# One block for two graph-attention stages, with the second stage's first scores ahead of the first stage's last context

### Which function is being tuned?

```python
# x: 128 graphs x 128 nodes x 384; adj: 128 x 128 per graph, zeros and ones
h = relu(layernorm(x))
# first stage, layers l = 0, 1
u_left  = einsum(h, h @ W_left[l].T) / sqrt(384)
u_right = einsum(h, h @ W_right[l].T) / sqrt(384)
u = u_left * upper_and_diagonal(adj) + u_right * transpose(strict_upper(adj))
e = exp(u) * adj
ctx = (e / (sum(e) + 1e-10)) @ (h @ W_lin[l].T + b_lin[l])
h = relu((ctx - mean) / (std_unbiased + 1e-3) * ln_a[l] + ln_b[l])
x = x + h                                   # after layer 1
# second stage
h = relu(layernorm(x))
p = softmax(h @ h.T / sqrt(384)) * adj
attn = p / (sum(p) + 1e-10)
ctx = strict_upper(attn) @ (h @ W_left.T + b_left) + diag(attn) * (h @ W_self.T + b_self) \
    + strict_lower(attn) @ (h @ W_right.T + b_right)
out = x + relu((ctx - mean) / sqrt(var + 1e-12) * gamma + beta)
```

### What does the change do?

Both stages share one block, and semaphores (`tensor_done`, `scalar_done`, `vector_done`, `gpsimd_done`, `split_done`) stand where the end of the first block stood. TensorE leaves the first stage's last context out of its list there and makes it in the second stage, behind the scores of t = 0 and ahead of its first values. ScalarE and VectorE split the three transposed chunks that those scores read (`turned`, `turned_low`) earlier in the last stretch of the first stage. The centring of the last group (`tail_c`) goes from VectorE to ScalarE, GpSimd forms its scale and bias (`tail_inverse`) ahead of the masks, plus `b1` (`tail_plus_b`) goes from t = 1 to t = 0, and the residual goes to an earlier place in t = 1. In the last group, the two steps `q` of each variance go to ScalarE (`square`), and the order of the last steps and of two stores is changed.

```diff
...
             n, use = q_table[job]
             return pq[n], q_full[n], q_empty[n], use
+        last_turned, last_context = bank_of("ht", A, groups, KC - 1), bank_of("ctx", B, LAST, G - 1)
+        kept["tensor_done"] = (last_context[1], last_context[3])
+        kept["scalar_done"] = (last_context[2], last_context[3])
+        kept["vector_done"] = (last_turned[2], last_turned[3])
+        kept["gpsimd_done"] = (val_lo_ready[B], G * groups)
+        kept["split_done"] = (w_ready, 8 + KC)
         def norms(n, g):
...
                     values(s, g, parts)
                 elif step == "scores":
                     scores(s, g)
+                elif step == "context":
+                    context(s, g)
                 else:
-                    context(s, g)
+                    kept["last_context"] = lambda: context(B, LAST)
         @block.scalar
         def _(act):
...
             last_e_high(0)
             turned(A, groups, (0,))
             last_e_high(1)
+            turned(A, groups, (1,))
             val_high(B, LAST, (1,))
-            turned(A, groups, (1,))
-            val_high(B, LAST, (2,))
             turned(A, groups, (2,))
-            val_high(B, LAST, (3,))
+            val_high(B, LAST, (2, 3))
             context_out(B, LAST)
         @block.vector
...
             last_mask_exp(1)
             last_e_low(0)
             values_out(B, LAST, (1,))
+            turned_low(A, groups, (0,))
             last_e_low(1)
-            turned_low(A, groups, (0,))
+            turned_low(A, groups, (1,))
             values_out(B, LAST, (2,))
-            turned_low(A, groups, (1,))
+            turned_low(A, groups, (2,))
             values_out(B, LAST, (3,))
             last_values_low()
-            turned_low(A, groups, (2,))
         @block.gpsimd
         def _(pool):
...
-        block = ctx.enter_context(nc.Block())
         @block.sync
         def _(sp):
+            sp.wait_ge(*kept["tensor_done"])
+            sp.wait_ge(*kept["scalar_done"])
+            sp.wait_ge(*kept["vector_done"])
+            sp.wait_ge(*kept["gpsimd_done"])
             def iteration(t):
                 if 1 <= t < groups - 2:
...
             sp.wait_ge(out_ready, groups - 1)
             sp.dma_start(out_g[groups - 2][:, 0:G - 1], xin[:, 0:G - 1, :]).then_inc(out_stored, 16)
             store_last(1)
-            store_last(2)
             sp.wait_ge(out_ready, groups)
             sp.dma_start(out[(groups - 1) * G - 1], xin[:, G - 1, :]).then_inc(last_stored, 16)
+            store_last(2)
             sp.wait_ge(out_stored, 16 * (groups - 1))
             sp.wait_ge(last_stored, 16 * G)
...
                     wait_front(pe, t - 1)
                 scores(table)
+                if t == 0:
+                    kept["last_context"]()
+                    pe.wait_ge(*kept["split_done"])
+                    pe.wait_ge(*kept["scalar_done"])
+                    pe.wait_ge(*kept["gpsimd_done"])
                 for job in value_order(t):
                     if t < groups - 1 and job == ("ctx", 0):
                         transposes(t, table)
...
                     else:
                         context(t, job[1], table)
+            pe.wait_ge(*kept["vector_done"])
             for t in range(groups):
                 iteration(t)
...
                     act.wait_ge(full, use)
                     act.activation(ht_hi[:, k, :], bank[:], ACT.Relu).then_inc(ht_hi_ready, 1)
+                if t == 0:
+                    act.wait_ge(inv_ready[TAIL], 1)
+                    for i in range(G):
+                        z = act.activation(tail_c[:, i, 0:H], tail_c[:, i, 0:H], ACT.Identity, scale=inv[TAIL][:, 3, i:i + 1],
+                                           bias=inv[TAIL][:, 2, i:i + 1])
+                    z.then_inc(tail_centred, 1)
             def last_iteration(t):
                 table = jobs(t)
...
                     act.wait_ge(inv_ready[END], t)
                     act.activation(zc[(t - 1) % 2][:, i, 0:H], c[(t - 1) % 2][:, i, 0:H], ACT.Identity, scale=inv[END][:, 3, i:i + 1],
                                    bias=inv[END][:, 2, i:i + 1]).then_inc(z_ready[END], 1)
+                def square(i):
+                    at = slice(i, i + 1)
+                    _, _, landed, use = bank_of(("ctx", i), table)
+                    act.wait_ge(landed, use)
+                    act.activation(q[:, 0, at], z_sum[:, t % 2, at], ACT.Identity, scale=SUM_EPS,
+                                   bias=c[t % 2][:, i, H:H + 1]).then_inc(last_q, 1)
+                    act.wait_ge(last_q, i + 1)
+                    act.activation(q[:, 1, at], q[:, 0, at], ACT.Identity, scale=q[:, 0, at]).then_inc(last_eps, 1)
                 crosses(table)
                 last_high(LEFT, 0)
...
                 diagonals(0)
                 last_high(RIGHT, 1)
                 own_out(1)
+                square(0)
                 last_high(LEFT, 2)
                 before_centre(2)
                 last_high(RIGHT, 2)
                 own_out(2)
                 diagonals(1)
+                before_centre(3)
+                square(1)
                 last_high(LEFT, 3)
-                before_centre(3)
                 last_high(RIGHT, 3)
+                square(2)
                 own_out(3)
+                square(3)
+            act.wait_ge(*kept["vector_done"])
+            act.wait_ge(*kept["gpsimd_done"])
             for t in range(groups - 1):
                 iteration(t)
             last_iteration(groups - 1)
...
                                                 bank[:, 0:H + 1], ALU.mult, ALU.add).then_inc(empty, 1)
+            def before_centre():
+                for i in range(G):
+                    dve.scalar_tensor_tensor(before_c[:, i, 0:H], before_c[:, i, 0:H], before_mv[:, i, 0:1], a1[:], ALU.subtract,
+                                             ALU.mult).then_inc(before_step, 1)
+            before_centre()
+            dve.wait_ge(*kept["tensor_done"])
+            dve.wait_ge(*kept["gpsimd_done"])
             dve.memset(own[:, :, H:HV], 1.0)
             for w in (LEFT, RIGHT):
                 dve.memset(val_hi[w][:, :, H:H + 1].bitcast(F32), 1.0)
...
                 last = dve.memset(val_lo[w][:, :, H:HV].bitcast(F32), 0.0)
             last.then_inc(consts_set, 1)
+            dve.wait_ge(*kept["scalar_done"])
             dve.tensor_scalar(tail_rsum[:, 0, :], tail_c[:, :, H], SUM_EPS, None, ALU.add).then_inc(tail_rsum_step, 1)
             dve.wait_ge(tail_rsum_step, 1)
             dve.reciprocal(tail_rsum[:, 1, :], tail_rsum[:, 0, :]).then_inc(tail_rsum_step, 1)
-            def before_centre():
-                for i in range(G):
-                    dve.scalar_tensor_tensor(before_c[:, i, 0:H], before_c[:, i, 0:H], before_mv[:, i, 0:1], a1[:], ALU.subtract,
-                                             ALU.mult).then_inc(before_step, 1)
             def before_scale(graphs):
...
                 if t >= 1:
                     moments(END, t - 1, c[(t - 1) % 2])
                 else:
-                    before_centre()
                     before_scale((0, 1))
                 value_out(LEFT, 0, table)
                 sum_scores(t, table)
...
                     low_row = slice(LOW_ROW, LOW_ROW + 1)
                     dve.tensor_tensor(kept["bias_rows"][low_row], bias[low_row], kept["bias_rows"][low_row].bitcast(F32),
                                       ALU.subtract).then_inc(bias_split, 1)
+                    dve.wait_ge(tail_step, 2)
+                    dve.wait_ge(tail_loaded, 16)
+                    dve.scalar_tensor_tensor(tail_x[:], tail_c[:, :, 0:H], 0.0, tail_x[:], ALU.max,
+                                             ALU.add).then_inc(tail_ready, 1)
                 if t == 0:
                     dve.wait_ge(tail_divided, 1)
...
                 dve.wait_ge(empty, use)
                 dve.scalar_tensor_tensor(q[:, 0, :], z_sum[:, t % 2, :], SUM_EPS, c[t % 2][:, :, H], ALU.mult,
                                          ALU.add).then_inc(q_ready, 1)
-                if t == 0:
-                    dve.wait_ge(inv_ready[TAIL], 1)
-                    for i in range(G):
-                        z = dve.tensor_scalar(tail_c[:, i, 0:H], tail_c[:, i, 0:H], mv[TAIL][:, i, 0:1],
-                                              inv[TAIL][:, 3, i:i + 1], ALU.subtract, ALU.mult)
-                    z.then_inc(tail_centred, 1)
-                if t == 1:
-                    dve.wait_ge(tail_step, 2)
-                    dve.wait_ge(tail_loaded, 16)
-                    dve.scalar_tensor_tensor(tail_x[:], tail_c[:, :, 0:H], 0.0, tail_x[:], ALU.max,
-                                             ALU.add).then_inc(tail_ready, 1)
             def last_iteration(t):
                 table = jobs(t)
...
                     _, _, landed, use = bank_of(("ctx", i), table)
                     own_c, at = c[t % 2][:, i, :], slice(i, i + 1)
```

(37 more changed lines are left out.)

### What does the profiler show before the change?

The page is one execution under the profiler, slowest core; times in us unless marked ns, Lnnn a source line. Parts: engine busy times, 40 slices in busy tenths (PEclk is TensorE's granted clock), DMA queues, the critical chain, the costliest instruction groups (busy, mean ns, idle before and its releaser), DMA issues. The chain is left out here.

```text
span 345.7 us, 5308 instructions; the slowest of 8 cores (343.4 to 345.7 us)
## 1 busy us (share of the span) xinstructions
PE 331.7 (96%) x1905; PEld 309.6 (90%) x1905; DVE 267.6 (77%) x576; ACT 169.0 (49%) x336; POOL 198.7 (57%) x239
## 2 busy tenths in 40 slices
PE   8999999999999999999999999989999999799990
PEld 8889889889889989989989988989999999799990
DVE  5766786747475768755868798789999999959796
ACT  2635563635438334529461785537407606526330
POOL 4025473502740893825778524415948999996961
PEclk9989999999999999999999999999999999989997
DMA  7983270010591000057200436310264010250222
GB/s 168 284 224 71 72 232 4 18 43 3 105 110 54 1 0 2 2 187 207 70 1 0 136 110 168 91 30 2 92 180 126 0 32 0 95 178 5 93 91 91
DMA packets 27337, 29.18 MB, mean 84 GB/s; under 512 B 1328, under 2 KB 27056, under 8 KB 27312
## 3 DMA queue, kind: packets, MB, share of 16 engines
q1 hardware_dynamic: 27168, 28.65, 30.4%
q10 hardware_dynamic: 144, 0.20, 0.2%
HBM read 23.34 MB, written 5.51 MB: 83 GB/s over the span
## 5 line engine op out<-in xcount | busy, mean ns | idle before, releaser
L659 DVE TENSOR_TENSOR pt_lo<-pp,pt_hi 128x512 fp32r<-128x512 f32 x48 | 32.5, 683 | 27.6 <-ACT pt_hi L471 27.4
L934 POOL TENSOR_TENSOR val_lo<-val,val_hi 128x384 fp32r<-128x384 f32 x31 | 29.9, 973 | 41.0 <-ACT val_hi L478 40.7
L471 ACT CAST pt_hi<-pp 128x512 fp32r<-128x512 f32 x48 | 28.1, 585 | 49.4 <-PE pp L369 49.3
L1257 PE MATMUL l_pq<-kept_w_hi,ht_split 128*128 128x384 f32 x144 | 48.9, 340 | 0.0
L1258 PE MATMUL l_pq<-kept_w_lo,ht_split 128*128 128x384 f32 x144 | 48.4, 336 | 0.0
L1259 PE MATMUL l_pq<-kept_w_hi,ht_split 128*128 128x384 f32 x144 | 48.4, 336 | 0.0
L478 ACT CAST val_hi<-val 128x384 fp32r<-128x384 f32 x32 | 16.1, 514 | 31.6 <-DVE val L672 31.5
L1815 POOL TENSOR_TENSOR l_val_lo<-l_val,l_val_hi 128x384 fp32r<-128x384 f32 x24 | 23.6, 1013 | 9.2 <-ACT l_val_hi L1343 9.2
L1257 PEld LDWEIGHTS l_pq<-kept_w_hi,ht_split 128*128 128x128 f32 x144 | 27.1, 188 | 0.3 <-DVE l_val L1488 0.2
L1258 PEld LDWEIGHTS l_pq<-kept_w_lo,ht_split 128*128 128x128 f32 x144 | 27.1, 188 | 0.0
L1259 PEld LDWEIGHTS l_pq<-kept_w_hi,ht_split 128*128 128x128 f32 x144 | 27.1, 188 | 0.0
(11 more groups left out here) (247 smaller groups left out, 1063.5 us busy)
## 6 DMA issues: line engine op xcount, KB each, us to landing
xres<-in_x SPq DMA_DIRECT2D x4, 768.0 KB, 5.4
xin<-x_scratch SPq DMA_DIRECT2D x4, 768.0 KB, 7.1
xin<-in_x SPq DMA_DIRECT2D x3, 768.0 KB, 8.8
x_scratch<-xres SPq DMA_DIRECT2D x3, 768.0 KB, 4.1
adj_tr<-in_adj_t SPq DMA_DIRECT2D x8, 256.0 KB, 4.1
adj_n<-in_adj SPq DMA_DIRECT2D x8, 256.0 KB, 5.5
l_xres<-x_scratch SPq DMA_DIRECT2D x2, 768.0 KB, 8.3
out<-l_xres SPq DMA_DIRECT2D x2, 768.0 KB, 4.6
```

What stands on the lines that cost most here:

```text
L471: act.copy(pt_hi[:, m, w, :], bank[:]).then_inc(pt_hi_ready[s], 1)
L659: dve.tensor_tensor(pt_lo[:, m, w, :], bank[:], pt_hi[:, m, w, :].bitcast(F32), ALU.subtract).then_inc(empty, 1)
L934: pool.tensor_tensor(val_lo[:, i, 0:H], val[:, i, :], val_hi[:, i, 0:H].bitcast(F32), ALU.subtract).then_inc(val_lo_ready[s], 1)
L1257: pe.matmul(out_ap, l_hi, r_hi, start=(first and n == 0), stop=False)
```

### How long did it take before?

| what | kernel before |
|---|---|
| median of 3 runs, us | 347.66 |
| profiled execution: time / span, us | 347.46 / 345.7 |
| spans of the eight cores, us | 343.4 to 345.7 |
| granted TensorE clock, mean of each core | 0.983 to 0.991 |
| PE busy | 331.7 us (96%) |
| DVE busy | 267.6 us (77%) |
| POOL busy | 198.7 us (57%) |
| ACT busy | 169.0 us (49%) |

### Faster or slower?

New time over old: 0.9907, so faster.

The changed kernel takes 344.02 us (median of 5 runs, 343.85 to 344.92) where the kernel before takes 347.51 us in the same set of runs. The ratio is 0.9907, 95% interval 0.9892 to 0.9923, so 2.7 to 3.8 us are gained. The profiled cores have spans of 340.3 to 342.3 us (343.4 to 345.7 us before) and mean granted clocks of 0.993 to 0.996 (0.983 to 0.991 before).

A forecast was written before the change was run, and what follows sets the result against it. The prediction took TensorE, busy for 96% of the span, to bound the kernel almost everywhere. Its terms, 2.9 + 0.8 + 0.8 = 4.5 us, all on the path, gave 343.2 us, range 341.5 to 345.9 us.

The forecast's parts named there:

- The stop: Second stage, third group's transposes: GpSimd about 3 us earlier removes the 2.2 us stop and most slow-matmul loss, 2.9 us.
- The price of the clock: First matmuls behind the 2.2 us stop: six take 0.32 us instead of 0.18 us, about 0.9 us more.
- The border of the two stages: Between last context and first scores: block's end (0.83 us stand) disappears, wait for ScalarE's 0.48 us copy stays; 0.8 us.
- The end: End of the chain: residual (0.47 us) leaves VectorE's last stretch, two small variance steps go to ScalarE; 0.8 us together.
- The strongest way to the other side: Second stage's first two groups: added work makes VectorE or ScalarE late, 3.1 us stop moves, border adds 0.83 us; 348.5 us.

### Why was the prediction right or wrong?

The forecast was 343.2 us (341.5 to 345.9); measured were 344.02 us, a gain of 3.5 us instead of 4.5 us. The direction held, and so did the size of two of the three terms, one of them partly by luck; the largest term was mis-sized. On a core whose clock had fallen in the kernel before (core 1), the gain is made up of 0.77 us from the border of the two stages (the end of the first stage's last value product) to the second scores of the second stage (t = 1), 1.95 us from there to the scores of its last group (t = 3), 0.46 us in that group and 0.3 us behind the last matmul.

- **Main cause of the measured gain.** The stop of 2.2 us ahead of the transposes of the second stage's third group (t = 2) is gone, and with it the fall of TensorE's clock that followed on half of the cores and cost them 1.6 us; a shorter stop has taken its place, so that 1.95 us of these 3.8 us are won on a core whose clock had fallen. The fall of the clock is most of it: on a core that had kept its clock the same stretch gained only 0.4 us. With GpSimd's addition of b1 and the residual that reads it put back to their old places, the 2.2 us stop came back and the kernel took 345.53 us, 1.5 us more (1.2 us by the ratios to the kernel before). The rest of the gain is the border, which put into the old kernel alone brought TensorE's last matmul 0.75 us forward (346.76 us), and the last group's new order, which alone gave 346.40 us.

- **The stop: 2.9 us forecast, 1.95 us found on a core whose clock had fallen.** This is the step that failed. The prediction moved the addition into the group before, "where GpSimd waits for VectorE", and put no price on its new place. GpSimd did reach the input of the t = 2 transposes in time. And there were waits to fill: with the addition elsewhere GpSimd stood 3.5 us there (0.65 us for VectorE, the rest for ScalarE), nearly the 3.64 us of the addition. But the work behind it is GpSimd's share of the transposes of t = 1, above all four small steps (128 x 4 elements) that make an inverse for them. With the addition in t = 1, GpSimd began these steps 43.3 us after the border; with it in t = 0, 44.1 us after. At that later moment VectorE is in a run of operations with two inputs in SBUF, the residual that the change also moved there among them, and the four steps take 4.7 us instead of 3.7 us. TensorE therefore stands 1.3 us at the transposes of t = 1, on seven of eight cores. With VectorE held back until the four steps were made, they took 1.9 us and that stop was gone. On six cores TensorE also stands 0.6 us for VectorE at the scores of t = 3, a wait that the left-over work of the first stage (the parts of the diff named `tail`) brings too when it is put in alone (0.5 us on the cores that kept their clock).

- **The price of the clock: 0.9 us forecast, 1.6 us found.** The prediction counted six slow matmuls behind the stop. The 12 transposes ahead of them were slow as well (2.22 us on a core whose clock fell, 1.53 us on one whose clock didn't). So the old stop cost 3.8 us in all, the new waits give back 1.9 us, and the two misses partly cancel, which is luck.

- **Why the new stop costs less than the old one.** After stops of 2.0 to 2.2 us TensorE's clock fell on 19 of 40 profiled cores (five kernels with such a stop), after stops of 1.3 us on none of 14 (two kernels), and after stops of 1.6 us on none of 8 (the changed kernel with VectorE held back). The time is that of the slowest core, so one such core of eight is enough for the kernel to pay. With the addition of b1 and its residual put back, the seven cores that kept their clock ended their matmuls only 0.3 us later than in the changed kernel, the one core that lost it 1.8 us later.

- **The border of the two stages: 0.8 us forecast, 0.37 us found by the first values, 0.77 us by the scores of t = 1.** The sum came out, but half of it by a way that the forecast didn't name, which is luck. The stop of 0.83 us at the end of the block went, and the wait for ScalarE's copy of the last context stayed, as forecast; it is 0.62 us, and with it only 0.37 us are won. By the trace the further 0.4 us come from VectorE: its centring of the group before now runs ahead of its waits, and TensorE's 0.3 us wait for it at the scores of t = 1 is gone. That the centring does this wasn't tried by itself.

- **The end: 0.8 us forecast, 0.76 us found in the trace.** Only 0.3 us of them lie behind TensorE's last matmul, where the prediction looked for them: the residual of the group before has left the last steps, but now stands right behind that matmul. The other 0.46 us were won in the last group's own matmuls. Alone in the old kernel the last group's steps brought the time to 346.40 us, about 1.0 us less; taken out of the changed kernel they cost 1.3 us. There they also pay off arrears of VectorE that the left-over work makes: without them TensorE waits 0.8 us for a low part in the last group, with them not at all.

- **The parts alone don't add up to the whole, and the prediction priced them as if each stood for itself.** The left-over work of the first stage, which the prediction held to be most of the gain, brought nothing when put in alone (347.19 us): the stop just moved from t = 2 to t = 1, was still 2.0 us long, and the clock still fell on five cores. Together with the border it brought 0.57%, where the border alone brought 0.21%. The traces show how the border helps: GpSimd's scale and bias for the centring are ready 27.4 us after the border instead of 28.4 us, and the four steps start 44.1 us after it instead of 45.2 us, so that the stop is 1.3 us and the clock stays. That VectorE's earlier centring is what moves them fits the traces, but it wasn't tried by itself.

- **The strongest way to the other side** (a late VectorE or ScalarE, so that the stop only moves) is near to what the left-over work does alone, though there the lateness is GpSimd's. In the whole change it happened too, but with 1.3 us, shorter than any stop behind which the clock was seen to fall.

### What carries over to other kernels?

When work is moved on a helper engine, look not only at the wait that it ended but at the next thing that the helper makes for the bottleneck in the place where the work goes: here a stop of 2.2 us became one of 1.3 us one group sooner. Read a stop together with the clock behind it and on every core, since the slowest core sets the time: with the addition of b1 put back to its old place, seven cores ended their matmuls within 0.3 us of the changed kernel, and the eighth, whose clock fell, 1.8 us later. And test the parts alone as well as together: the left-over work of the first stage, worth nothing by itself, was worth about 1.3 us on top of the border (ratios to the kernel before 0.9979 and 0.9943).

### What did the runs show of the hardware?

A tiny operation of GpSimd can take twice as long beside a large one of VectorE without any wait in the lists. A step on 128 x 4 elements, recorded with 1.01 us where it began 0.04 us ahead of a 128 x 1024 subtraction of VectorE, had 2.10 us where the two began together; with VectorE held back it had 1.01 us, and the four steps together fell from 4.7 us to 1.9 us. The loser can be either engine: VectorE's residual of 128 x 1536 took 1.76 us on the core where it began 0.11 us ahead of GpSimd's next step, which then took 1.71 us instead of 0.20 us, and 2.61 us on the core where GpSimd's next subtraction began 0.02 us ahead of it (269.63 against 269.65 us).

The Trainium skill, "SBUF — State Buffer", section "Who interferes with whom", says that a VectorE instruction with two SBUF inputs contends with a GpSimd instruction that reads SBUF, and that "Issue order, not op shape, decides who blocks." The traces agree in both cases of the residual (starts 0.11 and 0.02 us apart) and for the step that began 0.04 us ahead. Where the step had 2.10 us, the recorded starts are 0.01 us apart, and they don't tell which of the two was issued first.

The clock's answer to a stop isn't the same on all cores. Behind stops of equal length (2.2 us) the granted clock over the next 4 us was 0.74 on one core and 1.00 on another. What tells these cores apart stays open.
